# Last groups of a mixture-of-experts layer resized, with a ring of row chunks and two row arrays

## The chip, the cores and the metric

One core of a Trainium2 chip. The metric is the device time of one execution in microseconds, median of three runs.

## The reference

Sixteen sequences of 256 tokens, width 128, go through attention, a top-2 mixture of 8 experts, a selective scan, and the same mixture again, each with a layer norm and a residual:

```python
x = L0_attn_a_x                                   # 16 x 256 x 128
x = x + _L0_attn_a_ref(_layernorm(x), ...)        # 16 heads
x = x + _L0_ffn_ref(_layernorm(x), gate_w, w1, w2)
x = x + _L0_attn_b_ref(_layernorm(x), ...)        # selective scan, 16 states
x = x + _L0_ffn_ref(_layernorm(x), gate_w, w1, w2)

def _L0_ffn_ref(hidden_states, gate_w, w1, w2):
    ...
    top_vals, top_idx = jax.lax.top_k(x @ gate_w, 2)
    top_w = jax.nn.softmax(top_vals, axis=1)
    combine = einsum('tke,tk->te', one_hot(top_idx, 8), top_w)
    h = relu(einsum('td,edf->etf', x, w1))        # 128 -> 512
    expert_out = einsum('etf,efd->etd', h, w2)    # 512 -> 128
    final = einsum('etd,te->td', expert_out, combine)
```

## The kernel before

The program is 29 phases of 16 halves; in each, every engine's instructions stand in a fixed order, in which attention of one sequence, the scan of others and expert blocks alternate. Each mixture layer takes its sequences in groups; a group is routed together, its rows are scattered by GpSimd into a DRAM array sorted by expert (padded to blocks of 128 rows), and a *run* works through the blocks: SP loads the block's expert weights (512 KB, a ring of four) and the rows (`stage`, four blocks a transfer), PE transposes, multiplies up and down, VectorE copies out, SP stores four blocks at a time. A group of n sequences makes a run of 31, 23, 19, 15 or 11 blocks for n = 6, 4, 3, 2 or 1. There is one array `xg` and one `stage`: the scatter of a run waits until the stage loads of the run before have landed, and its first stage load waits for that run's last transpose. When a whole run is stored, GpSimd gathers each sequence's rows back and VectorE adds them to `X`. `RUN_FIRST` says in which phase and half a run begins and over how many halves it is spread; `FINAL_FIRST` says where the last gathers stand. The scan of the last sequence ends in phase 26, and only expert work follows.

Of the kernel before, what the change touches and what calls it, by code (L numbers as in the profile page):

```python
# [20 lines left out]
P = 128  # L21
F32 = mybir.dt.float32
# [68 lines left out]
def moe_hybrid_kernel(nc, x, wqkT, wvT, b_qk, b_v, woT, b_o, W_x, W_dt, b_dt, A_logT, D_skip, W_out, b_out2,  # L91
                      gate_w, w1, w2, out):
    NSEQ, L, D = x.shape
    T = L // P
# [8 lines left out]
    HALVES = 16  # L103
    ROUNDS = H
    K = 2
    GROUPS = {1: (4, 4, 4, 4), 2: (6, 4, 2, 2, 2)}
    group_of = {ly: [(g, q) for g, n in enumerate(sizes) for q in range(n)] for ly, sizes in GROUPS.items()}
    GT = {ly: T * max(sizes) for ly, sizes in GROUPS.items()}
    GTM = max(GT.values())

    def slots_of(ly, g):

        return GROUPS[ly][g] * T * K

# [13 lines left out]
    RUNS = [(1, 0), (1, 1), (1, 2), (1, 3), (2, 0), (2, 1), (2, 2), (2, 3), (2, 4)]  # L128
    NBS = [blocks_of(*run) for run in RUNS]
    FIRST = [sum(NBS[:r]) for r in range(len(RUNS))]  # L130
    NSLOTS = [slots_of(*run) for run in RUNS]
    NB = max(NBS)
    STORES = [-(-n // 4) for n in NBS]
    SEGS = sorted(set(NSLOTS))
    WR = 4
    SCAN_FIRST = 9
    LATE = 7
# [10 lines left out]
    with ctx:  # L148
        def sb(name, shape, dt=F32):
            return ctx.enter_context(nc.sbuf_tensor(name, shape, dt))  # L150
# [4 lines left out]
        def sem(name):  # L155
            return ctx.enter_context(nc.semaphore(name))


        ident = sb("ident", [P, P])
# [76 lines left out]
        xnb, top, topi, eb, gbuf, pos, tw = ({} for _ in range(7))  # L236
# [21 lines left out]
        cnt = sb("cnt", [P, NB])  # L258


        stage = sb("stage", [P, NB, P])
        wring = sb("wring", [P, WR, 2, FF])
        xT = sb("xT", [P, 2, P])
        hid = sb("hid", [P, 2, FF])
        eos = sb("eos", [P, 2, 4 * P])
        wcat = nc.dram_tensor("wcat", [E, P, 2 * FF], F32).ap()
        xg = nc.dram_tensor("xg", [NB * P, P], F32).ap()
        yg = {(ly, n): nc.dram_tensor(f"yg{ly}{n}", [blocks_of(ly, n) * P, P], F32).ap() for ly, n in RUNS}
        xg_v = xg.rearrange("(b p) d -> p b d", p=P)


        hb = [bank("h_bank0"), bank("h_bank1")]
# [11 lines left out]
        c_pool, c_dve, c_act = sem("const_pool"), sem("const_dve"), sem("const_act")  # L284
        s_xin = [sem(f"xin_loaded{n}") for n in range(NSEQ)]
        s_zero = sem("xg_zeroed")
        s_scat = sem("rows_scattered")
        s_xg = [sem(f"stage_loaded{n}") for n in range(max(STORES))]
        s_yg = [sem(f"rows_stored{n}") for n in range(2)]
        s_g = {(ly, n): sem(f"gathered{ly}{n}") for ly in (1, 2) for n in range(2)}  # L290
        s_out = sem("out_stored")
# [60 lines left out]
        def pair(r, j):  # L352
# [4 lines left out]
        run_pe = Runs(sem("run_pe"), [[e for j in range(PAIRS[r] + 1) for e in [f"dn{b}" for b in pair(r, j - 1)]  # L357
                                       + [f"T{b}" for b in pair(r, j)] + [f"up{b}" for b in pair(r, j)]] for r in range(len(RUNS))])
# [8 lines left out]

        def rows_scattered(r):

            return 16 * sum(NSLOTS[:r + 1])  # L370

        def stage_loads(r, j):

            return 16 * sum(1 for s in STORES[:r + 1] if j < s)

        def stores_done(r, j):

# [2 lines left out]
        def all_stored(r, parity):  # L380
# [1 line left out]
            return 16 * sum(len(range(parity, s, 2)) for s in STORES[:r + 1])  # L382

        RUN_FIRST = {(1, 0): (6, 0, 34), (1, 1): (10, 0, 38), (1, 2): (14, 0, 38), (1, 3): (18, 0, 34), (2, 0): (20, 4, 42),
                     (2, 1): (23, 0, 26), (2, 2): (25, 0, 17), (2, 3): (26, 3, 17), (2, 4): (27, 4, 17)}

# [1 line left out]
        for b in range(NSEQ):  # L390
            head[b], tail_a[b + 1] = b, b
            n = SCAN_FIRST + b
            front[n], middle[n + 1], tail_s[n + 2] = b, b, b
        FINAL_FIRST = [(23, 4), (24, 4), (25, 0), (25, 8), (26, 4), (26, 10), (27, 6), (28, 5)]
        PHASES = 29

        def final_at(n, half, later=0):

            return [b for i, (p, h) in enumerate(FINAL_FIRST) for b in (2 * i, 2 * i + 1) if (n - p) * HALVES + half - h == later]

        def prepared(n):

# [81 lines left out]
        @block.sync  # L484
        def _(sp):
            def load_block_weights(r, b):

                ly = RUNS[r][0]
                n = FIRST[r] + b
                if n >= WR:  # L490
                    before, at = block_at(n - WR)
                    sp.wait_ge(*run_pe.at(f"dn{at}", before))
                e = sp.value_load(eb[ly][0:1, RUNS[r][1], b:b + 1], min_val=0, max_val=E - 1)
                sp.dma_start(wring[:, n % WR].rearrange("p a f -> p (a f)"),
                             wcat[bass.ds(e, 1)].rearrange("o p f -> p (o f)")).then_inc(w_ring[n % WR], 16)

            def load_stage(r, j):

                if j == 0:
                    sp.wait_ge(s_scat, rows_scattered(r))  # L500
                    if r:
                        sp.wait_ge(*run_pe.at(f"T{NBS[r - 1] - 1}", r - 1))
                n = slice(4 * j, min(4 * j + 4, NBS[r]))
                sp.dma_start(stage[:, n], xg_v[:, n]).then_inc(s_xg[j], 16)

            def store_rows(r, j):

                ly, g = RUNS[r]
                sp.wait_ge(*run_dve.at(f"o{min(4 * j + 3, NBS[r] - 1)}", r))
                n = min(4, NBS[r] - 4 * j)  # L510
                sp.dma_start(yg[ly, g].rearrange("(b p) d -> p b d", p=P)[:, 4 * j:4 * j + n],
                             eos[:, j % 2, 0:n * P].rearrange("p (b d) -> p b d", d=P)).then_inc(s_yg[j % 2], 16)

            sp.dma_start(X[:, 0], x_v[0]).then_inc(s_xin[0], 16)
            for dst, src in ((wqk_s, wqkT), (wv_s, wvT), (bqk_s, b_qk), (wo_s, woT)):
                sp.dma_start(dst[:], src).then_inc(w_attn, 16)
            for dst, src in ((bv_s, b_v), (bo_s, b_o)):
                sp.dma_start(dst[:], src.partition_broadcast(P)).then_inc(w_attn, 16)
            sp.dma_start(gate_s[:], gate_w).then_inc(w_gate, 16)
            for b in range(1, NSEQ):  # L520
                sp.dma_start(X[:, b], x_v[b]).then_inc(s_xin[b], 16)
            for e in range(E):
                sp.dma_start(wcat[e][:, 0:FF], w1[e]).then_inc(w_cat, 16)
                sp.dma_start(wcat[e][:, FF:2 * FF].rearrange("f (k d) -> f k d", k=FC),
                             w2[e].rearrange("(k f) d -> f k d", f=P)).then_inc(w_cat, 16)
            sp.wait_ge(c_pool, CONSTS)
            sp.dma_start(xg_v, stage[:]).then_inc(s_zero, 16)
            sp.wait_ge(w_cat, 16 * 2 * E)
            sp.wait_ge(s_zero, 16)
            for r, (ly, g) in enumerate(RUNS):  # L530
                sp.wait_ge(*route_dve[ly].at("eb", g))
                for b in range(WR):
                    load_block_weights(r, b)
                for j in range(STORES[r]):
                    load_stage(r, j)
                for b in range(WR, NBS[r]):
                    load_block_weights(r, b)
                    if b % 4 == 3 and b >= 7:
                        store_rows(r, (b - 7) // 4)
                for j in range((NBS[r] - 8) // 4 + 1, STORES[r]):  # L540
                    store_rows(r, j)
            sp.wait_ge(s_out, 16 * NSEQ)

        W_ATTN = 16 * 6
# [4 lines left out]
        def _(pool):  # L549
# [89 lines left out]
            def scatter_rows(ly, g, n):  # L639

                r = RUNS.index((ly, g))
                if n == 0:
                    pool.wait_ge(*route_dve[ly].at("pos", g))
                    if r:
                        for j in range(STORES[r - 1]):
                            pool.wait_ge(s_xg[j], stage_loads(r - 1, j))
                    else:
                        pool.wait_ge(s_zero, 16)
                pool.indirect_dma_start(xg, bass.IndirectOffsetOnAxis(ap=pos[ly][:, g, n:n + 1], axis=0),  # L649
                                        xnb[ly][:, g % 2, n // K], None).then_inc(s_scat, 16)  # L650

            def gather_rows(ly, b, m):

# [232 lines left out]
        def _(dve):  # L886
# [9 lines left out]
            for n in range(2):  # L896
                r = LOW_COPY[n]
# [124 lines left out]
            def prep_norm(ly, b):  # L1022
                g, q = group_of[ly][b]
                if q == 0 and g >= 2:
                    dve.wait_ge(s_scat, rows_scattered(RUNS.index((ly, g - 2))))
                normalise(prep_dve[ly], prep_act[ly], b, *((p_mv, p_rs) if ly == 1 else (q_mv, q_rs)), xnb[ly][:, g % 2, q * T:(q + 1) * T], ("xn0", "xn"))

            def prep_top(ly, b):
# [188 lines left out]
        def _(pe):  # L1217
# [196 lines left out]
            def block_T(r, b):  # L1414

                if b % 4 == 0:
                    pe.wait_ge(s_xg[b // 4], stage_loads(r, b // 4))
                if b >= 2:
                    pe.wait_ge(*run_dve.at(f"o{b - 2}", r))
                elif r:  # L1420
                    last = NBS[r - 1]
                    pe.wait_ge(*run_dve.at(f"o{last - 2 + (b + last) % 2}", r - 1))
                pe.transpose(hb[b % 2][:, 0:P], stage[:, b], ident[:]).then_inc(*run_pe.done(f"T{b}", r))  # L1423

            def block_up(r, b):

# [138 lines left out]
```

## Time and profile before

| | |
|---|---|
| median of 3 runs | 1378.13 us (1374.69 to 1381.2) |
| the profiled execution's own time, and its span | 1373.47 us, 1371.7 us |
| PE, DVE, ACT, POOL busy | 79%, 62%, 53%, 40% |
| weight loads (`wring<-wcat`) | 191 of 512 KB |
| DMA over the span | 116 GB/s |

The span is what the profiler saw of the execution. PE is the busiest engine but not busy throughout; each stretch has its own limit, so the shares of the whole span say little of the last 140 us, where the change acts most.

### The profile page before, as it was taken

How to read it: one execution, taken by the hardware profiler on the slowest of the kernel's cores; microseconds unless marked ns; L12 is line 12 of the kernel's file. 1: busy time of each engine (PE TensorE's matmuls, PEld its weight loads, DVE VectorE, ACT ScalarE, POOL GpSimd, SP SyncE). 2: the span in 40 equal slices, each digit the busy share in tenths (PEclk: the TensorE clock that was granted, in tenths of full speed). 3: DMA queues.
4: the chain of work that ended last, by engine and by line, in shares of the span. 5: the costliest groups of instructions: out<-in, count | busy, mean ns of one | idle time of the engine just before them, and what ended most of it. 6: DMA issues, size and time to landing. Idle time of an engine off the chain costs nothing.

```text
span 1371.7 us, 19769 instructions
## 1 busy us (share of the span) xinstructions
PE 1089.3 (79%) x5797; PEld 810.3 (59%) x5797; DVE 850.5 (62%) x2958; ACT 722.4 (53%) x2042; POOL 543.2 (40%) x584
## 2 busy tenths in 40 slices
PE   3778779975998869798975698879889898887563
PEld 2455458743766535466742476667767686676462
DVE  3656746674787897688778664546656567563221
ACT  3777657774876766587763343444435345331110
POOL 3200310034254556644447765323443544543322
PEclk8555559965898975699977799999999999999777
DMA  9100226422242201233312154444443665447473
GB/s 260 48 0 1 81 72 190 125 70 88 70 141 81 62 24 62 68 103 114 106 31 77 56 148 133 125 137 147 152 157 88 209 193 155 133 148 224 138 221 106
DMA packets 105707, 155.86 MB, mean 114 GB/s; under 512 B 10016, under 2 KB 75680, under 8 KB 105472
## 3 DMA queue, kind: packets, MB, share of 16 engines
q1 hardware_dynamic: 92720, 134.31, 32.4%
q0 software_dynamic: 8528, 18.19, 4.5%
q10 hardware_dynamic: 4352, 2.10, 0.5%
q8 instruction: 47, 0.77, 0.2%
q14 instruction: 60, 0.49, 0.1%
HBM read 129.52 MB, written 29.23 MB: 116 GB/s over the span
## 4 chain that ended last, share of the span: by engine, by line
PE 56%; DVE 21%; ACT 9%; issue 5%; DMA 3%; another core or an unknown queue 3%; SPq 1%; POOL 1%; POOLq 0%; DVEq 0%; ACTq 0%
PE sc_bank L1346 12%; PE h_bank L1432 12%; PE h_bank L1441 11%; DVE Pw L996 5%; PE sc_bank L1287 4%; ACT sc_bank L740 4%; PE sc_bank L1363 4%; PE mix_bank L1270 3%; DVE nmx_b L941 2%; DVE rings L1007 2%; ACT qk L731 2%; PE prep_bank L1270 2%; PE h_bank L1423 2%; PE prep_bank L1254 1%
## 5 line engine op out<-in xcount | busy, mean ns | idle before, releaser
L598 POOL TENSOR_TENSOR rings<-Rs_b,Abc 128x512 f32<-128x512 f32 x128 | 163.4, 1279 | 351.0 <-DVE Pw L996 337.6
L812 ACT ACTIVATE hid<-h_bank 128x512 f32<-128x512 f32 x191 | 113.2, 598 | 316.8 <-PE h_bank L1432 264.1
L740 ACT ACTIVATE sc_bank<-sc_bank,nmx_b 128x256 f32<-128x256 f32 x512 | 228.1, 448 | 63.4 <-DVE nmx_b L941 58.4
L1346 PE MATMUL sc_bank<-Pw,upto 128*128 128x512 f32 x256 | 161.4, 716 | 93.1 <-DVE Pw L996 90.3
L1432 PE MATMUL h_bank<-xT,wring 128*128 128x128 f32 x1528 | 211.8, 295 | 12.7 <-DVE xT L1124 10.0
L941 DVE TENSOR_REDUCE nmx_b<-sc_bank 128x2 f32<-128x512 f32 x256 | 173.2, 685 | 68.1 <-PE sc_bank L1287 52.1
L1432 PEld LDWEIGHTS h_bank<-xT,wring 128*128 128x128 f32 x1528 | 194.3, 206 | 27.0 <-DVE xT L1124 17.0
L1441 PE MATMUL h_bank<-wring,hid 128*128 128x128 f32 x1528 | 197.3, 282 | 13.0 <-ACT hid L812 7.7
L1441 PEld LDWEIGHTS h_bank<-wring,hid 128*128 128x128 f32 x1528 | 184.5, 196 | 17.7 <-ACT hid L812 10.2
L1133 DVE COPY eos<-h_bank 128x128 f32<-128x128 f32 x191 | 54.0, 289 | 222.1 <-PE h_bank L1441 193.7
L662 POOL DMA_INDIRECT gbuf<-yg,pos x128 | 124.6, 974 | 137.0 <-DMA yg<-eos 69.5
L649 POOL DMA_INDIRECT xg<-xnb,pos x128 | 129.0, 1008 | 88.7 <-issue 31.1
L1287 PE MATMUL sc_bank<-qk 24*128 24x256 f32 x512 | 145.6, 419 | 13.0 <-ACT sc_bank L740 12.6
L1287 PEld LDWEIGHTS sc_bank<-qk 24*128 24x128 f32 x512 | 89.9, 251 | 109.8 <-issue 63.1
L996 DVE SCALAR_TENSOR_TENSOR Pw<-rings,bc_b,du_b 128x128 f32<-128x128 f32 x512 | 148.8, 353 | 0.6 <-PE sc_bank L1346 0.6
L1007 DVE SCALAR_TENSOR_TENSOR rings<-sc_bank,bc_b,rings 128x128 f32<-128x128 f32 x512 | 142.9, 341 | 0.8 <-PE sc_bank L1346 0.8
L1346 PEld LDWEIGHTS sc_bank<-Pw,upto 128*128 128x128 f32 x256 | 42.8, 210 | 111.7 <-DVE Pw L996 108.0
L740 ACT ACTIVATION_READ_ACCUMULATOR sc_bank<-sc_bank,nmx_b 128x1 f32 x512 | 105.5, 206 | 0.0
L775 ACT ACTIVATE rings<-rings 128x512 f32<-128x512 f32 x128 | 80.0, 625 | 36.7 <-POOL rings L598 36.7
L1363 PEld LDWEIGHTS sc_bank<-ident,rings 128*128 128x128 f32 x576 | 82.2, 210 | 29.1 <-issue 28.1
L785 ACT ACTIVATE rings<-rings,scan_eps 128x512 f32<-128x512 f32 x128 | 91.4, 714 | 0.2
L1124 DVE COPY xT<-h_bank 128x128 f32<-128x128 f32 x191 | 47.7, 284 | 67.7 <-PE h_bank L1423 54.7
(173 smaller groups left out, 1488.3 us busy)
## 6 DMA issues: line engine op xcount, KB each, us to landing
wring<-wcat SPq DMA_DIRECT2D x191, 512.0 KB
stage<-xg SPq DMA_DIRECT2D x41, 256.0 KB, 5.4
yg<-eos SPq DMA_DIRECT2D x41, 256.0 KB
wcat<-in_w SPq DMA_DIRECT2D x16, 256.0 KB, 5.7
X<-in_x SPq DMA_DIRECT2D x16, 128.0 KB, 5.5
xg<-xnb,pos POOLq DMA_INDIRECT x128
gbuf<-yg,pos POOLq DMA_INDIRECT x128
out<-X ACTq DMA_DIRECT2D x16, 128.0 KB
```

The source lines that it names most:

```text
L598: pool.tensor_tensor(exp_slot(k).rearrange("p (n d) -> p n d", d=D), Rs[:, c].unsqueeze(1).broadcast_to([P, 4, D]), Abc[:, s].rearrange("p ...
L649: pool.indirect_dma_start(xg, bass.IndirectOffsetOnAxis(ap=pos[ly][:, g, n:n + 1], axis=0), xnb[ly][:, g % 2, n // K], None).then_inc(s_sc ...
L662: pool.indirect_dma_start(gbuf[ly][:, b % 2, c, k], None, yg[ly, g], bass.IndirectOffsetOnAxis(ap=pos[ly][:, g, n:n + 1], axis=0)).then_in ...
L740: last = act.activation(s[:, c * L:(c + 1) * L], s[:, c * L:(c + 1) * L], ACT.Exp, bias=nmx_b[:, b % 2, c, r:r + 1], accum_out=Z_b[:, b % ...
L941: dve.tensor_reduce(nmx_b[:, b % 2, :, r], sc[round_bank(b, r)][:].rearrange("p (c m) -> p c m", c=T), AX.X, ALU.max, negate=True).then_in ...
L996: last = dve.scalar_tensor_tensor(out=Pw[:, c, n * D:(n + 1) * D], in0=e, scalar=bc[:, c, n:n + 1], in1=du[:, c, :], op0=ALU.mult, op1=ALU ...
L1007: last = dve.scalar_tensor_tensor(out=rec_slot(k)[:, s], in0=sc[2 + k % 2][:, s], scalar=bc[:, c, N + n:N + n + 1], in1=rec_slot(k)[:, s], ...
L1287: last = pe.matmul(sc[round_bank(b, r)][:, c * L:(c + 1) * L], qk[rows, g, 0, c * P:(c + 1) * P], qk[rows, g, 1, :], start=True, stop=True)
L1346: last = pe.matmul(sc[2 + k % 2][:], w[:], v, start=(m == 0), stop=(m == len(products) - 1))
L1363: last = pe.matmul(y, rec_slot(k)[:, n * D:(n + 1) * D], ident[:], start=False, stop=(k % 4 == 3 and n == 3))
L1432: last = pe.matmul(hb[b % 2][:, f], wring[:, n % WR, 0, f], xT[:, b % 2], start=True, stop=True)
L1441: last = pe.matmul(hb[b % 2][:, 0:P], hid[:, b % 2, f], wring[:, n % WR, 1, f], start=(k == 0), stop=(k == FC - 1))
```

## The change

Layer 2's groups become 6, 4, 3, 2, 1 sequences (the blocks are 99 as before), and the places of its runs and gathers move accordingly. `xg` becomes two arrays that runs use in turn, so a scatter waits for the run before the last one; both are cleared at the start. `stage` is a ring of six chunks of four blocks, and a chunk's load waits only for the transposes of the chunk six before. SP begins a run with two stage chunks and then two weights, and brings later chunks between the weights. For three runs of layer 2 (`EARLY`) SP does so before the last store of the run before.

```diff
-    GROUPS = {1: (4, 4, 4, 4), 2: (6, 4, 2, 2, 2)}
+    GROUPS = {1: (4, 4, 4, 4), 2: (6, 4, 3, 2, 1)}
...
+    RING = 6
+    ZEROS = 2 * -(-NB // (4 * RING))
+    CHUNK = [sum(STORES[:r]) for r in range(len(RUNS))]
+    EARLY = [RUNS.index(run) for run in ((2, 1), (2, 3), (2, 4))]
...
-        stage = sb("stage", [P, NB, P])
+        stage = sb("stage", [P, 4 * RING, P])
...
-        xg = nc.dram_tensor("xg", [NB * P, P], F32).ap()
+        xg = [nc.dram_tensor(f"xg{n}", [NB * P, P], F32).ap() for n in range(2)]
...
-                     (2, 1): (23, 0, 26), (2, 2): (25, 0, 17), (2, 3): (26, 3, 17), (2, 4): (27, 4, 17)}
+                     (2, 1): (23, 0, 26), (2, 2): (25, 0, 22), (2, 3): (26, 7, 17), (2, 4): (27, 9, 13)}
...
-        FINAL_FIRST = [(23, 4), (24, 4), (25, 0), (25, 8), (26, 4), (26, 10), (27, 6), (28, 5)]
+        FINAL = [(23, 4, (0, 1)), (24, 4, (2, 3)), (25, 0, (4, 5)), (25, 5, (6, 7)), (25, 10, (8, 9)), (27, 1, (10, 11)), (27, 8, (12,)),
+                 (27, 12, (13, 14)), (28, 6, (15,))]
...
                 if j == 0:
-                    sp.wait_ge(s_scat, rows_scattered(r))
-                    if r:
-                        sp.wait_ge(*run_pe.at(f"T{NBS[r - 1] - 1}", r - 1))
-                n = slice(4 * j, min(4 * j + 4, NBS[r]))
-                sp.dma_start(stage[:, n], xg_v[:, n]).then_inc(s_xg[j], 16)
+                    sp.wait_ge(*rows_scattered(r))
+                m = CHUNK[r] + j
+                if m >= RING:
+                    before = max(q for q in range(len(RUNS)) if CHUNK[q] <= m - RING)
+                    sp.wait_ge(*run_pe.at(f"T{min(4 * (m - RING - CHUNK[before]) + 3, NBS[before] - 1)}", before))
+                n, o = min(4, NBS[r] - 4 * j), 4 * (m % RING)
+                sp.dma_start(stage[:, o:o + n], xg_v[r % 2][:, 4 * j:4 * j + n]).then_inc(stage_loaded(r, j)[0], 16)
...
-            for r, (ly, g) in enumerate(RUNS):
+            def begin(r):
+
+                ly, g = RUNS[r]
                 sp.wait_ge(*route_dve[ly].at("eb", g))
-                for b in range(WR):
+                load_stage(r, 0)
+                load_stage(r, 1)
+                for b in range(2):
                     load_block_weights(r, b)
-                for j in range(STORES[r]):
-                    load_stage(r, j)
+
+            for r in range(len(RUNS)):
+                if r not in EARLY:
+                    begin(r)
+                    for b in range(2, WR):
+                        load_block_weights(r, b)
+                load_stage(r, 2)
                 for b in range(WR, NBS[r]):
+                    if b % 4 == 0 and 3 <= b // 4 + 1 < STORES[r]:
+                        load_stage(r, b // 4 + 1)
                     load_block_weights(r, b)
                     if b % 4 == 3 and b >= 7:
                         store_rows(r, (b - 7) // 4)
-                for j in range((NBS[r] - 8) // 4 + 1, STORES[r]):
+                last = STORES[r] - 1
+                for j in range((NBS[r] - 8) // 4 + 1, last):
                     store_rows(r, j)
+                if r + 1 in EARLY:
+                    begin(r + 1)
+                    for b in range(2, WR):
+                        load_block_weights(r + 1, b)
+                store_rows(r, last)
...
-                    if r:
-                        for j in range(STORES[r - 1]):
-                            pool.wait_ge(s_xg[j], stage_loads(r - 1, j))
+                    if r >= 2:
+                        for j in range(max(STORES[r - 2] - RING, 0), STORES[r - 2]):
+                            pool.wait_ge(*stage_loaded(r - 2, j))
```

## Rows read from the trace of the kernel before

**Rows 1.** Timeline, 1195 to 1312 us: start, us, engine, line, operation [idle before].

```profile
1231.90 1.16 PE L1441 MATMUL h_bank<-wring,hid 128*128 128x128 f32 x8 [0.69 <-ACT hid L812]
...
1245.52 0.69 PE L1423 MATMUL h_bank<-ident,stage 128*128 128x128 f32 x2 [8.29 <-DMA stage<-xg]
...
1297.68 2.07 PE L1441 MATMUL h_bank<-wring,hid 128*128 128x128 f32 x8 [0.69 <-ACT hid L812]
```

**Rows 2.** Chain that ended last, its last 320 us: start, us, what.

```profile
1305.40 6.57 DMA stage<-xg
...
1324.33 5.57 DMA wring<-wcat
```

**Rows 3.** Busy time by stretch: stretch, length, engines, granted clock, DMA share, GB/s.

```profile
1246.00:1305.00 59.00, 41.30 (x276) 37.64 (x275) 18.71 (x81) 10.22 (x20) 17.23 (x18) 0.79 0.54 160
...
1320.00:1352.00 32.00, 27.53 (x217) 24.95 (x216) 8.71 (x32) 7.77 (x13) 0.00 (x0) 1.00 0.67 213
1352.00:1372.00 20.00, 0.00 (x0) 0.00 (x0) 2.42 (x8) 0.00 (x0) 7.56 (x8) 0.57 0.18 50
```

More of the change, by code:

```diff
@@ L266, in moe_hybrid_kernel @@
         wcat = nc.dram_tensor("wcat", [E, P, 2 * FF], F32).ap()
-        xg = nc.dram_tensor("xg", [NB * P, P], F32).ap()
+        xg = [nc.dram_tensor(f"xg{n}", [NB * P, P], F32).ap() for n in range(2)]
         yg = {(ly, n): nc.dram_tensor(f"yg{ly}{n}", [blocks_of(ly, n) * P, P], F32).ap() for ly, n in RUNS}
-        xg_v = xg.rearrange("(b p) d -> p b d", p=P)
+        xg_v = [x.rearrange("(b p) d -> p b d", p=P) for x in xg]
         hb = [bank("h_bank0"), bank("h_bank1")]
@@ L286, in moe_hybrid_kernel @@
         s_zero = sem("xg_zeroed")
-        s_scat = sem("rows_scattered")
-        s_xg = [sem(f"stage_loaded{n}") for n in range(max(STORES))]
+        s_scat = [sem(f"rows_scattered{n}") for n in range(2)]
+        s_xg = [sem(f"stage_loaded{n}") for n in range(RING)]
         s_yg = [sem(f"rows_stored{n}") for n in range(2)]
@@ L368, in rows_scattered, with stage_loaded, stage_slot @@
         def rows_scattered(r):
-            return 16 * sum(NSLOTS[:r + 1])
-        def stage_loads(r, j):
-            return 16 * sum(1 for s in STORES[:r + 1] if j < s)
+            return s_scat[r % 2], 16 * sum(NSLOTS[r % 2:r + 1:2])
+        def stage_loaded(r, j):
+            m = CHUNK[r] + j
+            return s_xg[m % RING], 16 * (m // RING + 1)
+        def stage_slot(r, b):
+            return 4 * ((CHUNK[r] + b // 4) % RING) + b % 4
         def stores_done(r, j):
@@ L393, in moe_hybrid_kernel @@
             front[n], middle[n + 1], tail_s[n + 2] = b, b, b
-        FINAL_FIRST = [(23, 4), (24, 4), (25, 0), (25, 8), (26, 4), (26, 10), (27, 6), (28, 5)]
+        FINAL = [(23, 4, (0, 1)), (24, 4, (2, 3)), (25, 0, (4, 5)), (25, 5, (6, 7)), (25, 10, (8, 9)), (27, 1, (10, 11)), (27, 8, (12,)),
+                 (27, 12, (13, 14)), (28, 6, (15,))]
         PHASES = 29
         def final_at(n, half, later=0):
-            return [b for i, (p, h) in enumerate(FINAL_FIRST) for b in (2 * i, 2 * i + 1) if (n - p) * HALVES + half - h == later]
+            return [b for p, h, bs in FINAL for b in bs if (n - p) * HALVES + half - h == later]
         def prepared(n):
@@ L499, in load_stage @@
                 if j == 0:
-                    sp.wait_ge(s_scat, rows_scattered(r))
-                    if r:
-                        sp.wait_ge(*run_pe.at(f"T{NBS[r - 1] - 1}", r - 1))
-                n = slice(4 * j, min(4 * j + 4, NBS[r]))
-                sp.dma_start(stage[:, n], xg_v[:, n]).then_inc(s_xg[j], 16)
+                    sp.wait_ge(*rows_scattered(r))
+                m = CHUNK[r] + j
+                if m >= RING:
[3 more added lines that the diff above has]
+                sp.dma_start(stage[:, o:o + n], xg_v[r % 2][:, 4 * j:4 * j + n]).then_inc(stage_loaded(r, j)[0], 16)
             def store_rows(r, j):
@@ L526, in _ @@
             sp.wait_ge(c_pool, CONSTS)
-            sp.dma_start(xg_v, stage[:]).then_inc(s_zero, 16)
+            for o in range(0, NB, 4 * RING):
+                n = min(4 * RING, NB - o)
+                for v in xg_v:
+                    sp.dma_start(v[:, o:o + n], stage[:, 0:n]).then_inc(s_zero, 16)
             sp.wait_ge(w_cat, 16 * 2 * E)
-            sp.wait_ge(s_zero, 16)
-            for r, (ly, g) in enumerate(RUNS):
+            sp.wait_ge(s_zero, 16 * ZEROS)
+            def begin(r):
+                ly, g = RUNS[r]
                 sp.wait_ge(*route_dve[ly].at("eb", g))
-                for b in range(WR):
+                load_stage(r, 0)
+                load_stage(r, 1)
+                for b in range(2):
                     load_block_weights(r, b)
-                for j in range(STORES[r]):
-                    load_stage(r, j)
+            for r in range(len(RUNS)):
[4 more added lines that the diff above has]
+                load_stage(r, 2)
                 for b in range(WR, NBS[r]):
+                    if b % 4 == 0 and 3 <= b // 4 + 1 < STORES[r]:
+                        load_stage(r, b // 4 + 1)
                     load_block_weights(r, b)
@@ L643, in scatter_rows @@
                     pool.wait_ge(*route_dve[ly].at("pos", g))
-                    if r:
-                        for j in range(STORES[r - 1]):
-                            pool.wait_ge(s_xg[j], stage_loads(r - 1, j))
-                    else:
-                        pool.wait_ge(s_zero, 16)
-                pool.indirect_dma_start(xg, bass.IndirectOffsetOnAxis(ap=pos[ly][:, g, n:n + 1], axis=0),
-                                        xnb[ly][:, g % 2, n // K], None).then_inc(s_scat, 16)
+                    if r >= 2:
+                        for j in range(max(STORES[r - 2] - RING, 0), STORES[r - 2]):
+                            pool.wait_ge(*stage_loaded(r - 2, j))
+                    else:
+                        pool.wait_ge(s_zero, 16 * ZEROS)
+                pool.indirect_dma_start(xg[r % 2], bass.IndirectOffsetOnAxis(ap=pos[ly][:, g, n:n + 1], axis=0),
+                                        xnb[ly][:, g % 2, n // K], None).then_inc(s_scat[r % 2], 16)
             def gather_rows(ly, b, m):
@@ L1024, in prep_norm @@
                 if q == 0 and g >= 2:
-                    dve.wait_ge(s_scat, rows_scattered(RUNS.index((ly, g - 2))))
+                    dve.wait_ge(*rows_scattered(RUNS.index((ly, g - 2))))
                 normalise(prep_dve[ly], prep_act[ly], b, *((p_mv, p_rs) if ly == 1 else (q_mv, q_rs)), xnb[ly][:, g % 2, q * T:(q + 1) * T], ("xn0", "xn"))
@@ L1416, in block_T @@
                 if b % 4 == 0:
-                    pe.wait_ge(s_xg[b // 4], stage_loads(r, b // 4))
+                    pe.wait_ge(*stage_loaded(r, b // 4))
                 if b >= 2:
@@ L1422, in block_T @@
                     pe.wait_ge(*run_dve.at(f"o{last - 2 + (b + last) % 2}", r - 1))
-                pe.transpose(hb[b % 2][:, 0:P], stage[:, b], ident[:]).then_inc(*run_pe.done(f"T{b}", r))
+                pe.transpose(hb[b % 2][:, 0:P], stage[:, stage_slot(r, b)], ident[:]).then_inc(*run_pe.done(f"T{b}", r))
             def block_up(r, b):
```

## The prediction

> The change acts in the tail, from about 1232 us on. The scan is nearly over there, and what is left is expert runs fed by SP's weight loads, with PE waiting at each run boundary. The run of sequences 10 and 11 ends on PE at 1233.06; the first transpose of the next run comes at 1245.52, after 8.29 us of idle time ended by the stage load [rows 1]. The second boundary is the same: PE ends the run at 1299.75 [rows 1], and the stage load that lets the last run begin lands at 1311.97 [rows 2]. The last run's 15 blocks then take until about 1352, near 2.7 us each, with waits for weights inside [rows 2] and DMA at 213 GB/s [rows 3].
>
> The sum. Second boundary: the last group can now be scattered into the other array, and its first chunk and weights are asked for before the previous run's last store, so I take off 12 us. Last run: 11 blocks instead of 15, 11 us less. The four moved blocks go to the run before, where they fill the first gap of 12 us; but its successor holds sequence 14, is routed a phase later and scattered in one burst at the start of phase 26, so it begins about 6 us later: plus 6. After the last block, four gathers instead of eight in the closing 20 us [rows 3]: 5 us less. Other boundaries give 2 to 3 us, and the longer setup (two arrays cleared, more constants) takes 1 back. Together about 24 us: 1354.
>
> I hold back from more because weight traffic stays: the same 30 blocks are left after 1232, and 1246 to 1305 moved only 160 GB/s [rows 3].
>
> The strongest way to the other side: the tail is bound by DMA, so the gaps return as weight waits, while SP, held at the late group's scatter, sends the previous run's last store late and with it the gathers behind it; then about 1386 us.
>
> Predicted 1354 us, range 1340 to 1369; faster by over 0.5% 0.85, within 0.5% 0.09, slower by over 0.5% 0.06.

## The result and the profile after

The changed kernel takes 1352.85 us (median of 10 runs, 1348.91 to 1360.02) against 1378.14 us before (10 runs): ratio 0.9824, 95% interval 0.9797 to 0.985. The profiled execution took 1352.02 us, its span is 1350.3 us, 21.4 us shorter than before.

The boundary wait that cost most before is gone. This row of the timeline before is PE's first transpose of the last run:

```profile
1312.33 0.69 PE L1423 MATMUL h_bank<-ident,stage 128*128 128x128 f32 x2 [12.58 <-DMA stage<-xg]
```

These rows of the timeline after show PE in the tail: the last product of the run ahead of it, and for each of the last two runs the first transpose and the last product.

```profile
1248.31 1.92 PE L1474 MATMUL h_bank<-wring,hid 128*128 128x128 f32 x8
...
1250.70 0.41 PE L1456 MATMUL h_bank<-ident,stage 128*128 128x128 f32 x2
...
1297.48 1.16 PE L1474 MATMUL h_bank<-wring,hid 128*128 128x128 f32 x8 [0.69 <-ACT hid L845]
...
1299.12 0.41 PE L1456 MATMUL h_bank<-ident,stage 128*128 128x128 f32 x2 [0.48 <-DVE eos L1166]
...
1333.59 1.16 PE L1474 MATMUL h_bank<-wring,hid 128*128 128x128 f32 x8 [0.69 <-ACT hid L845]
```

The last run begins 0.48 us after the run before it, where PE had waited 12.58 us for the stage load; no wait for a stage load is left at either boundary. What changed ahead of it stands in SP's queue. First before, then after (start, us from the first issue to the end of the last in the row, what):

```profile
1285.53 14.96 SPq L511 DMA_DIRECT2D yg<-eos  x2
1301.30 4.00 SPq L494 DMA_DIRECT2D wring<-wcat  x4
1305.40 3.86 SPq L504 DMA_DIRECT2D stage<-xg  x4
```

```profile
1291.42 1.14 SPq L516 DMA_DIRECT2D stage<-xg  x2
1294.01 5.70 SPq L504 DMA_DIRECT2D wring<-wcat  x4
1299.76 0.43 SPq L523 DMA_DIRECT2D yg<-eos  x1
```

Before, the last store (waiting for the last copy) and then four weight loads stood ahead of the stage load, though the rows' last scatter had been issued at 1291.97 and finished on GpSimd at 1292.93. After, the stage loads are first and the store last.

The tail, stretch by stretch, in the two traces:

| stretch | before | after | difference |
|---|---|---|---|
| start of the second-last run (15 blocks in both) | 1245.52 | 1250.70 | +5.2 |
| that run, to its last product | 54.2 | 47.9 | -6.3 |
| boundary | 12.6 | 0.5 | -12.1 |
| last run (15 blocks, then 11) | 38.8 | 35.6 | -3.1 |
| end, gathers and output | 20.6 | 15.6 | -5.1 |
| sum | | | -21.4 |

Busy time by stretch after, for the last run and the end (columns as in [rows 3]):

```profile
1299.10:1334.80 35.70, 27.05 (x187) 24.63 (x187) 11.05 (x42) 6.57 (x11) 11.36 (x12) 0.90 0.65 200
1335.00:1350.00 15.00, 0.00 (x0) 0.00 (x0) 1.31 (x5) 0.00 (x0) 3.79 (x4) 0.63 0.15 39
```

A block of the last run now takes 35.6 / 11 = 3.2 us against 38.8 / 15 = 2.6 before. GpSimd issues 12 gathers inside this stretch (x12); before, only the end of one fell inside the last run, the rest of that burst into the gap ahead of it.

### The profile page after: what moved, and what is told of

It reads as the page before. It is cut to its first block and busy times, and to the rows that moved or that the text cites. A ratio compares the mean times of both kernels' runs of the same rounds, so it can differ in the third digit from the quotient of the medians.

```text
span 1350.3 us, 19768 instructions
## 1 busy us (share of the span) xinstructions
PE 1090.2 (81%) x5797; PEld 814.4 (60%) x5797; DVE 850.9 (63%) x2958; ACT 722.4 (54%) x2042; POOL 541.9 (40%) x588
## 5 line engine op out<-in xcount | busy, mean ns | idle before, releaser
L773 ACT ACTIVATE sc_bank<-sc_bank,nmx_b 128x256 f32<-128x256 f32 x512 | 228.1, 448 | 59.4 <-DVE nmx_b L974 56.3
L1465 PE MATMUL h_bank<-xT,wring 128*128 128x128 f32 x1528 | 215.6, 299 | 22.0 <-DVE xT L1157 15.7
L1465 PEld LDWEIGHTS h_bank<-xT,wring 128*128 128x128 f32 x1528 | 198.0, 209 | 36.4 <-DVE xT L1157 24.0
L1029 DVE SCALAR_TENSOR_TENSOR Pw<-rings,bc_b,du_b 128x128 f32<-128x128 f32 x512 | 153.8, 362 | 0.6 <-PE sc_bank L1379 0.6
L618 POOL TENSOR_TENSOR X<-X,bo_s 128x256 f32<-128x256 f32 x16 | 11.6, 726 | 184.7 <-DVE a_xn L947 184.6
## 6 DMA issues: line engine op xcount, KB each, us to landing
xg<-stage SPq DMA_DIRECT2D x2, 1536.0 KB, 11.8
```

The costliest lines, as they stand in the source:

```text
L773: last = act.activation(s[:, c * L:(c + 1) * L], s[:, c * L:(c + 1) * L], ACT.Exp, bias=nmx_b[:, b % 2, c, r:r + 1], accum_out=Z_b[:, b % ...
L1029: last = dve.scalar_tensor_tensor(out=Pw[:, c, n * D:(n + 1) * D], in0=e, scalar=bc[:, c, n:n + 1], in1=du[:, c, :], op0=ALU.mult, op1=ALU ...
L1465: last = pe.matmul(hb[b % 2][:, f], wring[:, n % WR, 0, f], xT[:, b % 2], start=True, stop=True)
```

## The experiments

Each time is a median of 4 or 10 executions, except that of the last experiment, which is one execution. The kernel before took 1376.63 us on the chip of four of them and 1387.41 us on that of the two marked "second chip", so the two sets are compared by ratio to the kernel before on the same chip. A ratio stands with its 95% interval; it is not the quotient of the two medians and can differ from it by some tenths of a per cent.

### Groups and places alone

```diff
-    GROUPS = {1: (4, 4, 4, 4), 2: (6, 4, 2, 2, 2)}
+    GROUPS = {1: (4, 4, 4, 4), 2: (6, 4, 3, 2, 1)}
```

This is on the kernel before, with the new `RUN_FIRST` and `FINAL`.

> Kernel before with the new groups 6, 4, 3, 2, 1 and the new places of runs and gathers alone; one row array, one stage, SP's old order. Theory A (the gain is the wait at the run boundaries, taken away by the ring, the second array and SP's order): both waits of PE for a stage load stay, 8 to 13 us each; only the end is shorter (four gathers instead of eight, 5 us), so about 1371 us, 5 to 9 below 1378. Theory B (the gain is the shorter last run and the blocks moved forward): 15 to 20 below, about 1360.

Measured: 1382.74 us, ratio 1.004 (1.0016 to 1.0064): slower by 0.4%. Both theories missed it. PE's rows at the two boundaries, and its last product:

```profile
1257.76 1.06 PE L1442 MATMUL h_bank<-wring,hid 128*128 128x128 f32 x8
...
1270.90 0.69 PE L1424 MATMUL h_bank<-ident,stage 128*128 128x128 f32 x2 [11.64 <-DMA stage<-xg]
...
1318.86 1.16 PE L1442 MATMUL h_bank<-wring,hid 128*128 128x128 f32 x8 [0.69 <-ACT hid L813]
...
1333.20 0.69 PE L1424 MATMUL h_bank<-ident,stage 128*128 128x128 f32 x2 [13.18 <-DMA stage<-xg]
...
1367.09 1.16 PE L1442 MATMUL h_bank<-wring,hid 128*128 128x128 f32 x8 [0.69 <-ACT hid L813]
```

The four blocks moved into the run before end it 25.8 us later (1258.82 against 1233.06), as they stand among the last parts of the scan; they do not fill the boundary wait but push it back, and the wait stays. So the second-last run starts 25.4 us later than before (1245.52), and all behind it, with the shorter last run and end, gives back 13.7: the span is 1383.4 us. The run of 15 blocks takes 49.1 us instead of 54.2 though its boundary waits stay, and the last run takes 35.0 us for 11 blocks, with seven gathers inside it.

### Ring, two arrays and SP's order, old groups

```diff
-    GROUPS = {1: (4, 4, 4, 4), 2: (6, 4, 3, 2, 1)}
+    GROUPS = {1: (4, 4, 4, 4), 2: (6, 4, 2, 2, 2)}
```

This is on the kernel after, with the old `RUN_FIRST` and places of gathers.

> Kernel after with the old groups 6, 4, 2, 2, 2 and their old places: ring, two arrays and SP's new order alone. Theory A: both waits of PE for a stage load in the tail (8.29 and 12.58 us) fall under 2 us, about 16 to 20 below 1378, near 1360. Theory B, with the tail bound by DMA: the waits come back as waits for weights in the last two runs, and the time is 1370 or more.

Measured: 1362.16 us, ratio 0.9901 (0.9862 to 0.994). No wait for a stage load is left. But the last run of 15 blocks takes 48.3 us (1288.91 to 1337.19) against 38.8, so some 10 us return; eight gathers from 1296.36 on now run beside it. Theory A holds, less this.

### SP's order alone

```diff
-                for b in range(WR):
-                    load_block_weights(r, b)
-                for j in range(STORES[r]):
-                    load_stage(r, j)
+                if r not in EARLY:
+                    begin(r)
+                    for b in range(2, WR):
+                        load_block_weights(r, b)
...
+                if r + 1 in EARLY:
+                    begin(r + 1)
+                    for b in range(2, WR):
+                        load_block_weights(r + 1, b)
+                store_rows(r, last)
```

On the kernel before: `begin` issues stage chunks 0 and 1, weights 0 and 1 and then the other stage chunks. One `xg`, one `stage`, old groups.

> Kernel before with SP's order alone: a run begins with its stage loads ahead of the weights, and for three runs of layer 2 ahead of the last store of the run before; one array, one stage that still waits for the last transpose of the run before, old groups. If the order of SP's queue made the boundary waits, the second one falls from 12.58 us to under 3 us and the time is within 4 us of the ring alone, near 1362. If the shared array and stage made them, the waits stay over 8 us and the time is 1374 or more.

Measured: 1359.77 us, ratio 0.986 (0.9814 to 0.9906), as much as with the ring and the second array, as far as the two intervals tell. The second boundary:

```profile
1294.64 2.07 PE L1458 MATMUL h_bank<-wring,hid 128*128 128x128 f32 x8 [0.69 <-ACT hid L829]
1297.19 0.66 PE L1440 MATMUL h_bank<-ident,stage 128*128 128x128 f32 x2 [0.48 <-DVE eos L1150]
```

The wait of 12.58 us is 0.48 us with the old array and the old stage, and the first boundary shows no wait for its stage load either. The last run of 15 blocks takes 43.5 us (1297.19 to 1340.74), again with eight gathers beside it.

### New groups with SP's order, one array, one stage

The edit of the first experiment and that of the one above together, on the kernel before (second chip).

> New groups and places with SP's new order, but one row array and one stage as before, so that a run's scatter still waits for the stage loads of the run before, and its first stage load for that run's last transpose. The order alone with the old groups gave 1359.8 us, the groups alone with the old order 1382.7. If the order is all that the new groups need, this is 1351 to 1357 us, the time of the whole change. If the ring and the second array carry part of it, it is 1360 or more.

Measured: 1355.28 us (four executions, 1344.79 to 1366.07), ratio 0.9796 (0.9733 to 0.9859); the whole change has 0.9824 (0.9797 to 0.985). No part of the gain is seen to be missing without the ring and the second array, within intervals of 0.3 to 0.6% to either side.

### The whole change with SP's old order

```diff
-                if r not in EARLY:
-                    begin(r)
-                    for b in range(2, WR):
-                        load_block_weights(r, b)
-                load_stage(r, 2)
+                for b in range(WR):
+                    load_block_weights(r, b)
+                for j in range(3):
+                    load_stage(r, j)
...
-                if r + 1 in EARLY:
-                    begin(r + 1)
-                    for b in range(2, WR):
-                        load_block_weights(r + 1, b)
```

This is on the kernel after (second chip).

> Kernel after with SP's old order: at the start of a run four weights first, then stage chunks, and always after the last store of the run before; ring, two arrays and new groups stay. If SP's order is the cause, PE's waits for the stage load come back, over 8 us at both boundaries of the tail, and the time is 1372 to 1384. If the ring and the second array are the cause, the waits stay under 3 us and the time is under 1360.

Measured: 1388.17 us, ratio 1.001 (0.998 to 1.0039): the whole gain is gone, and the waits are back. (The 1372 to 1384 us expected were counted from 1378 us; on this chip the kernel before took 1387.41.)

```profile
1279.11 0.69 PE L1441 MATMUL h_bank<-ident,stage 128*128 128x128 f32 x2 [11.27 <-DMA stage<-xg]
...
1341.95 0.69 PE L1441 MATMUL h_bank<-ident,stage 128*128 128x128 f32 x2 [13.29 <-DMA stage<-xg]
```

With the two runs above this settles the cause of the boundary waits and of the gain. The order has two parts, stage ahead of weights and both ahead of the last store; they were not tried apart.

### Gathers held back

```diff
+                    if ly == 2 and b >= 10:
+                        pool.wait_ge(*run_pe.at(f"dn{NBS[-1] - 1}", len(RUNS) - 1))
```

This is on the kernel after, with the places of these gathers moved to the end and two phases added for them; the sums and output stores of these sequences move behind with the gathers.

> Kernel after with the gathers of sequences 10 to 15 held back until the last block's down product, so that no gather runs beside the last two runs. If the bursts of gathers slow the blocks, the run of 15 blocks, 47.9 us after the change, takes 36 to 40 us and the last run of 11 blocks, 35.6 us, takes 26 to 30; the end behind it grows by 20 gathers of 1.25 us each, about 25 us. If the weight loads themselves set the pace, both runs stay over 45 and 33 us.

Measured in a single execution: 1361.06 us. Busy time of the last two runs and the end:

```profile
1248.60:1286.20 37.60, 33.06 (x265) 30.33 (x265) 13.15 (x64) 9.94 (x19) 3.84 (x4) 1.00 0.82 259
1286.70:1314.30 27.60, 23.82 (x187) 21.62 (x187) 5.56 (x22) 6.57 (x11) 0.00 (x0) 1.00 0.65 201
1314.30:1359.00 44.70, 0.00 (x0) 0.00 (x0) 7.65 (x25) 0.00 (x0) 22.81 (x24) 0.52 0.22 57
```

The runs take 37.6 and 27.6 us instead of 47.9 and 35.6: 18.3 us come from what ran beside the blocks, and a block takes 2.5 us in both. The end grows by 29 us, so as a whole it loses.

## Why the prediction was right, and which of its steps were not

The forecast was 1354 us (1340 to 1369), the measurement 1352.85. The total came out, in part by luck. Of the terms, the second boundary and the end were right; the later start behind the moved blocks had the right size for another reason; the last run was mis-sized by 8 us, and 6 us from a run that the prediction gave no term made up for most of it.

**Main cause.** The gain is the order of SP's queue at the start of a run: the stage loads ahead of the weights, and both ahead of the last store of the run before. With the whole change but SP's old order the ratio to the kernel before was 1.001 (0.998 to 1.0039), and PE waited 11.27 and 13.29 us for the stage load at the two boundaries of the tail. With the new order alone, on the old groups, one array and one stage, the ratio was 0.986 (0.9814 to 0.9906), most of the whole change's 0.9824, and the second wait fell from 12.58 to 0.48 us.

**The second boundary, forecast at 12 us less: right in size, 12.1, only half right in cause.** The prediction named both the second row array and the earlier issue. The array and the ring carry no gain that could be measured: without them, the new groups and the new order gave 0.9796 (0.9733 to 0.9859), and the whole change 0.9824 (0.9797 to 0.985).

**The last run, forecast at 11 us less for four blocks less: mis-sized.** It fell only 3.1 us, from 38.8 to 35.6, as a block went from 2.6 to 3.2 us. The 2.7 us a block was read from a run with almost no gathers beside it: the burst of eight ahead of it had fallen into the boundary wait. The change puts 12 gathers beside the last run. With the gathers of the last six sequences held until the last product, it took 27.6 us, 2.5 a block. Two parts of the change each bring gathers there. With the old groups and places and the new order, the closed gap put eight beside the 15 blocks, and they took 43.5 us, or 48.3 with the ring and the arrays. With the new groups and places and the old order, the gap stayed open at 13.18 us, seven gathers stood inside the run, and its 11 blocks still took 35.0 us.

**The first gap, forecast as filled by the four moved blocks, with the next run 6 us later: the size was right, 5.2, the cause was not.** The prediction blamed the late scatter. The trace after shows no wait for rows there: PE ends the longer run at 1250.23 and transposes at 1250.70. It was the moved blocks themselves, which cost far more than the gap of 12 us. They stand among the last parts of the scan, and the run took 83.9 us with them and 55.0 without, 29 us more. The closed gap gave back 12.0, and the run began 11.8 us earlier, at 1166.30 instead of 1178.08. These are its first transposes, before and then after:

```profile
1178.08 0.38 PE L1423 MATMUL h_bank<-ident,stage 128*128 128x128 f32 x2
```

```profile
1166.30 0.44 PE L1456 MATMUL h_bank<-ident,stage 128*128 128x128 f32 x2 [2.42 <-DMA stage<-xg]
```

That the three add up to 5.2 is luck. With the new groups and the old order alone nothing was given back: that run ended 25.8 us later than before.

**Two or three us at other boundaries, and 1 us lost in a longer setup: not settled.** The 11.8 us are what the trace after had gained by then, but how much of it is the change's stays open. With the new order alone, on the old groups, the same run began at 1178.0 us, no earlier than before. And the run ahead of it began at 1071.8 us there and at 1053.2 with the new groups and the new order, in traces from two chips, though both kernels run the same instructions up to that point. The longer setup does not show: the first block's transpose stands at 188.7 us after and at 190.7 before.

**The second-last run: a term left out.** It fell from 54.2 to 47.9 us for the same 15 blocks. This came with the groups and places and not with the order: with these alone it took 49.1 us, with the whole change but SP's old order 49.6, and with the new order on the old groups 59.4 (58.9 with the ring and the arrays). The gathers and scatters that GpSimd runs beside it go the same way: 22 with the new order on the old groups, 16 before, 12 with the new groups in either order, and 4 where the gathers were held, with 37.6 us. No run separates them from the scan's last sums and the last sequences' routing, which also stand differently there.

**The end, forecast at 5 us less for four gathers instead of eight: right, 5.1.**

**The rival, that the closed gaps return as waits for weights: not seen.** From 1250.70 us on no row of PE in the trace after waits for a weight load.

**Expecting no more because the stretch from 1246 to 1305 us moved only 160 GB/s: wrong.** That was no bound of the DMA engines. With the gathers held, the same run of 15 blocks moved 259 GB/s and took 37.6 us.

**Resizing is not a gain by itself.** New groups alone were slower, 1.004 (1.0016 to 1.0064). With the ring, the arrays and the new order the old groups gave 0.9901 (0.9862 to 0.994) and the new ones 0.9824 (0.9797 to 0.985): once the boundaries are closed, the shorter last runs and end pay.

The Trainium skill's page "DMA: Bandwidth & Descriptors", section "Queues, rings and completion order", says that SP owns one row of rings and that each DMA engine consumes the descriptors of a ring in order. The trace before agrees as far as the order of issue goes: the four weight loads were issued from 1301.30, the stage load behind them at 1305.40, and it landed at 1311.97. How much of those 6.57 us was queueing no run here separates.

## What to carry to other kernels

When an engine waits at a boundary for a small transfer, look first at what stands ahead of it in the issuing queue: here it was a store that waited for the end of the old run, and 2 MB of weights that PE uses only behind the transposes. Reorder before adding buffers; the ring and the second array moved nothing measurable once the order was right. And price a stretch with what will run beside it afterwards: closing a gap, or moving gathers, puts beside the blocks what had hidden in the gap, and a block went from 2.6 to 3.2 us here.

## What the runs showed of the hardware

Gathers, with the sums and output stores that follow them, cost the blocks beside them more than the rate of DMA accounts for. In the trace after, eight gathers run from 1274.67 to 1284.42, and in the waits between 1250 and 1336 us ScalarE has one of 12.5 us, from 1274.09 on, that no event of this core ends:

```profile
ACT hid L845 <- remote: 12.5, 1, 12.5
```

The trace before has two of the kind beside its eight gathers from 1264.32 to 1274.04:

```profile
1271.41 0.60 ACT L812 ACTIVATE hid<-h_bank 128x512 f32<-128x512 f32 x1 [6.49 <-remote]
1275.65 0.60 ACT L812 ACTIVATE hid<-h_bank 128x512 f32<-128x512 f32 x1 [3.64 <-remote]
```

In the trace after, DMA moved 162 GB/s from 1276 to 1287 us, less than the 259 GB/s that the held run sustained, and nothing at all between 1286 and 1288. With the gathers held, no such wait is left, and the granted clock of both runs is 1.00, the level of 2.4 GHz, instead of a mean of 0.89 and 0.90; from 1276 to 1287 us, where PE was busy for 3.98 of 11 us, it had been 0.69. Not every run slowed beside gathers has it on ScalarE: with the new groups and the new order alone only VectorE waits so, 4.7 us at most, and the last two runs took 47.9 and 38.2 us. What the gathers hold up (completion signals, or a queue that the records do not show) stays open: the run moved the gathers, the sums and the output stores together.
